# Entry into the second attention layer: order of a fill, a normalization, gathers and splits

## What was changed

One stack buffer's fill (kst of index 0, used by the third item) moves from the end of the last expert to just before the first item. For the first two items VectorE normalizes, and GpSimd computes only the power and signals it. The first two gathers get a semaphore of their own, so that the first half of the first combine can begin with its first tile. The combines of batches 1 to 3 have new places (that of batch 3 from T_C0 + 0.6 to T_C0 - 4, ahead of the first maximum), as has the gather of batch 3 (from T_C0 - 8.9 to T_C0 - 8.5). The query split of the second item moves behind the first two maxima, that of the third behind the last one, and the third item's transposes, keys and key split move back as well. No arithmetic changes but the engine of two normalizations.

```diff
 semaphores: + x_pow gat_first
 # TensorE
                 def queries(n):
-                    yield t0 - 13.4
+                    yield t0 - (13.4 if n != NA + 2 else 12.9)
...
-                    elif n in (1, NA + 1):
+                    elif n in (1, NA + 1, NA + 2):
                         pe.wait_ge(sm["q_split"], n)
...
                 def keys_values(n):
-                    yield t0 - 8.8 if n else -15
+                    yield t0 - (8.8 if n != NA + 2 else 7.95) if n else -15
 # ScalarE
-    *(high(n, "k", kv_start(n) - 8.1 if n else -14.5) for n in ITEMS)
+    *(high(n, "k", kv_start(n) - (8.1 if n != NA + 2 else 7.1) if n else -14.5) for n in ITEMS)
 # GpSimd
                     if a != SELF:
                         yield t0 - 17
                         gp.wait_ge(sm["xn_var"], n + 1 if n < B else n - B + 1)
-                        power(0)
-                        last = normed(hb(n), xb(n), 0)
-                        last.then_inc(sm["xn_ready"], 1)
+                        if n in (NA, NA + 1):
+                            power(0, sm["x_pow"])
+                        else:
+                            power(0)
+                            normed(hb(n), xb(n), 0).then_inc(sm["xn_ready"], 1)
...
                 def gather(b):
-                    yield T_E0 + E_STEP * NE + 2 + 0.5 * b if b < 2 else start_of(NA + b - 2) - 16.9
+                    yield T_E0 + E_STEP * NE + 2 + 0.5 * b if b < 2 else T_C0 - (16.9, 8.5)[b - 2] if b < 4 else start_of(NA + b - 2) - 16.9
...
-    .then_inc(sm[f"gat_ld{b % 4}"], 16)
+    .then_inc(sm["gat_first" if b + t == 0 else f"gat_ld{b % 4}"], 16)
 # VectorE
                 def second_stacks():
                     for e, j in ((2, 1), (3, 2), (6, 0)):
-                        yield expert_start(e) + 8
+                        yield expert_start(e) + 8 if e < 6 else T_C0 - 3
...
                 def queries(n):
-                        yield (-97, -25)[n] if n < 2 else t0 - 21.4
+                        yield (-97, -25)[n] if n < 2 else t0 - (19.35 if n == NA + 1 else 21.4)
...
+                    if n in (NA, NA + 1):
+                        yield t0 - (21 if n == NA else 17.2)
+                        dve.wait_ge(sm["x_pow"], n - NA + 1)
+                        for t in range(TB):
+                            last = dve.tensor_scalar(hb(n)[:, t, :], xb(n)[:, t, :], mv[0][:, t, 0:1], rstd[0][:, t:t + 1], ALU.subtract, ALU.mult)
+                        last.then_inc(sm["xn_ready"], 1)
                     yield t0 - 12.45
                     dve.wait_ge(sm["hT_hi_s"], n + 1)
                     low(hT_hi, hT_lo, G[0]).then_inc(sm["hT_ready"], 1)
-                    yield from split(n, "q", t0 - 9.4)
+                    yield from split(n, "q", t0 - (5.6 if n == NA + 1 else 8.3 if n == NA + 2 else 9.4))
...
                 def combine(b):
-                    yield start_of(NA + b) - 23.4
-                    dve.wait_ge(sm[f"gat_ld{b % 4}"], 64 * (b // 4 + 1))
+                    at = T_C0 - (23.4, 12.3, 7.4, 4)[b] if b < 4 else start_of(NA + b) - 23.4
+                    yield at
+                    if b == 0:
+                        dve.wait_ge(sm["gat_first"], 32)
+                        dve.scalar_tensor_tensor(xres[:, 0, :], gat[:, 0, 0, 0, :], wsel[:, 0, 0:1], xres[:, 0, :], ALU.mult, ALU.add)
+                    dve.wait_ge(sm[f"gat_ld{b % 4}"], 64 * (b // 4 + 1) - (0 if b % 4 else 32))
                     for r in range(2):
                         if r:
-                            yield start_of(NA + b) - 22.4
+                            yield at + (1 if b != 1 else 0.3)
                             dve.wait_ge(sm["comb_a"], b + 1)
                         for t in range(TB):
+                            if b == 0 and r == 0 and t == 0:
+                                continue
                             tile = TB * b + t
...
-    *(split(n, "k", kv_start(n) - 7.4 if n else -14.3) for n in ITEMS)
+    *(split(n, "k", kv_start(n) - (7.4 if n != NA + 2 else 6.4) if n else -14.3) for n in ITEMS)
```

More of the change, by code:

```diff
@@ L51 @@
     ew_ld0 ew_ld1 ew_ld2 ew_ld3 xe_ld0 xe_ld1 xT_ps xT_s efc1_ps erelu efc2_ps y_ready st_y0 st_y1 kst_one
-    gat_ld0 gat_ld1 gat_ld2 gat_ld3 comb_a comb_s xh_s score_s spread_s srow_ps onehot sel_ps selT_s ohT_ps ohT_s sig_t
+    x_pow gat_first gat_ld0 gat_ld1 gat_ld2 gat_ld3 comb_a comb_s xh_s score_s spread_s srow_ps onehot sel_ps selT_s ohT_ps ohT_s sig_t
     mfc1_ps mgelu mfc2_ps proc_s upd_ps x_out st_out dchain pchain bn_s rsum_s'''.split()
@@ L940, in mod @@
                         act.activation(mg[:, i % 2, m, :], T_PS[:, m * P:(m + 1) * P], ACT.Gelu_apprx_tanh, bias=b1c[:, m:m + 1]).then_inc(sm["mgelu"], 1)
-                side_by_side(setup(), mask_rows(), *(queries(n) for n in ITEMS), *(high(n, "k", kv_start(n) - 8.1 if n else -14.5) for n in ITEMS), *(attention(n) for n in ITEMS),
+                side_by_side(setup(), mask_rows(), *(queries(n) for n in ITEMS), *(high(n, "k", kv_start(n) - (8.1 if n != NA + 2 else 7.1) if n else -14.5) for n in ITEMS), *(attention(n) for n in ITEMS),
                              *(ffn(f) for f in range(B)), *(route(g) for g in range(len(GROUPS))), *(expert(e) for e in range(NE)),
@@ L1101, in gather @@
                             gp.indirect_dma_start(gat[:, b % 4, t, r, :], None, moe_out, bass.IndirectOffsetOnAxis(ap=slu[:, TB * b + t, r:r + 1], axis=0),
-                                                  bounds_check=NE * CAP, oob_is_err=False).then_inc(sm[f"gat_ld{b % 4}"], 16)
+                                                  bounds_check=NE * CAP, oob_is_err=False).then_inc(sm["gat_first" if b + t == 0 else f"gat_ld{b % 4}"], 16)
                 def mod(i):
@@ L1437, in _ @@
                 side_by_side(setup(), mask_rows(), first_weights(), second_stacks(), *(queries(n) for n in ITEMS),
-                             *(split(n, "k", kv_start(n) - 7.4 if n else -14.3) for n in ITEMS), *(values(n) for n in ITEMS),
+                             *(split(n, "k", kv_start(n) - (7.4 if n != NA + 2 else 6.4) if n else -14.3) for n in ITEMS), *(values(n) for n in ITEMS),
                              *(attention(n) for n in ITEMS), *(ffn(f) for f in range(B)), *(route(g) for g in range(len(GROUPS))),
```

## The program it belongs to

```python
# first layer, after its attention and feed-forward
x = x + _L0_xattn_ref(_layernorm(x), ctx_1024, mask, ...)
# mixture of experts: top 2 of 8, capacity 256 each, the eighth expert is the identity
x = x + _L0_ffn_ref(_layernorm(x), router_w, router_b, experts_inter, experts_out)
# second cross attention: 16 heads of 16, no mask
x = x + _L1_xattn_ref(_layernorm(x), ctx_1024, ctx_1024, W_q, b_q, W_k, b_k, W_v, b_v, W_o, b_o)
...
def _mha(Q, K, V, ...):
    q = (Q @ W_q.T + b_q).reshape(B, L, H, dk).transpose(0, 2, 1, 3)
    k = (K @ W_k.T + b_k).reshape(B, L, H, dk).transpose(0, 2, 1, 3)
    v = (V @ W_v.T + b_v).reshape(B, L, H, dk).transpose(0, 2, 1, 3)
    scores = jnp.einsum('bqhd,bkhd->bhqk', q, k) / scale
    attn = jax.nn.softmax(scores, axis=-1)
    out = jnp.einsum('bhqk,bkhd->bqhd', attn, v)
```

## The kernel as it stood

| | before |
|---|---|
| median of 3 runs | 928.17 us (926.31 to 931.82) |
| profiled execution, its own time | 926.6 us |
| its span | 924.9 us |
| busy TensorE / VectorE / ScalarE / GpSimd | 772.4 / 574.9 / 412.8 / 393.5 us |
| 560 to 600 us: TensorE busy | 38.63 of 40 us, granted clock 1.00 |
| 625 to 650 us: TensorE, VectorE, GpSimd busy | 5.10, 12.48, 21.34 of 25 us, clock 0.50 |
| 650 to 665 us: the same | 7.58, 7.62, 13.07 of 15 us, clock 0.50, DMA share 0.85 |
| 665 to 680 us: the same | 8.36, 11.89, 11.82 of 15 us, clock 0.73, DMA share 0.61 |
| 730 to 760 us: the same | 27.60, 29.01, 14.50 of 30 us, clock 1.00 |

### Its profile

How to read it: one execution, slowest core, us unless ns; L and a number is a source line. 1 busy time by engine, 2 the same in 40 slices (tenths; PEclk the granted TensorE clock), 3 DMA queues, 4 the chain that set the end, 5 groups by cost and what they waited for, 6 DMA issues and landing times.

```text
span 924.9 us, 16921 instructions
## 1 busy us (share of the span) xinstructions
PE 772.4 (84%) x6582; PEld 627.4 (68%) x6582; DVE 574.9 (62%) x1216; ACT 412.8 (45%) x679; POOL 393.5 (43%) x379
## 2 busy tenths in 40 slices
PE   5578999999999878999953999971568999779897
PEld 4455777777777656999852888861445667548896
DVE  6556887888888753778883013104667998745332
ACT  3135666666667666564510211110134666554232
POOL 8733375344344553636444220008864354123200
PEclk9669999999999999999985999995579999989999
DMA  8975778887788502301053543522885856500011
GB/s 186 175 103 90 125 107 116 119 115 97 98 123 107 84 3 92 115 2 41 18 197 102 176 145 58 120 68 68 137 118 71 123 82 88 54 1 8 16 35 35
DMA packets 77116, 83.72 MB, mean 91 GB/s; under 512 B 8910, under 2 KB 72397, under 8 KB 76992
## 3 DMA queue, kind: packets, MB, share of 16 engines
q1 hardware_dynamic: 73786, 76.44, 47.3%
q0 software_dynamic: 3072, 6.04, 2.8%
q10 hardware_dynamic: 178, 0.16, 0.1%
HBM read 36.70 MB, written 10.11 MB: 51 GB/s over the span
## 4 chain that ended last, share of the span: by engine, by line
PE 56%; DVE 15%; DMA 10%; SPq 7%; issue 5%; POOL 4%; ACT 3%; POOLq 0%; DVEq 0%; ACTq 0%
PE ps L185 7%; DVE nmax L1241 6%; PE ps L187 6%; PE ps L186 6%; PE ps L561 6%; SPq L405 6%; PE ps L720 6%; PE ps L734 5%; DMA kst<-mask_dram 5%; PE ps L623 4%; PE ps L583 3%; PE ps L773 3%; PE ps L783 3%; PE ps L209 3%; DMA qst<-q_parts 2%
## 5 line engine op out<-in xcount | busy, mean ns | idle before, releaser
L1241 DVE TENSOR_REDUCE nmax<-ps 128x4 f32<-128x1024 f32 x192 | 234.5, 1223 | 90.2 <-PE ps L561 88.5
L856 ACT ACTIVATE prob<-ps 128x1024 f32<-128x1024 f32 x192 | 196.3, 1023 | 77.3 <-PE ps L583 74.7
L1012 POOL TENSOR_TENSOR rstd<-var,half 128x2 f32<-128x2 f32 x56 | 44.9, 801 | 286.4 <-DVE var L1181 216.9
L561 PE MATMUL ps<-kst,qst 50*128 50x256 f32 (+1 forms) x768 | 100.6, 344 | 44.7 <-DVE nmax L1241 28.8
L561 PEld LDWEIGHTS ps<-kst,qst 50*128 50x128 f32 (+1 forms) x768 | 61.1, 197 | 90.7 <-DVE nmax L1241 57.9
L623 PE MATMUL ps<-prob,vext 128*32 128x256 f32 x1536 | 107.9, 400 | 0.6 <-ACT oext L869 0.6
L583 PE MATMUL ps<-qst,kst 51*128 51x256 f32 (+1 forms) x768 | 82.2, 292 | 16.6 <-ACT prob L856 10.1
L583 PEld LDWEIGHTS ps<-qst,kst 51*128 51x128 f32 (+1 forms) x768 | 61.2, 192 | 23.5 <-ACT prob L856 14.2
L1101 POOL DMA_INDIRECT gat<-moe_out,slu x32 | 35.7, 1116 | 72.4 <-DMA moe_out<-vext 63.8
L623 PEld LDWEIGHTS ps<-prob,vext 128*32 128x32 f32 x1536 | 41.3, 112 | 32.4 <-issue 4.3
L1020 POOL TENSOR_SCALAR hres<-xres,mv,rstd 128x256 f32<-128x256 f32 x48 | 59.2, 1240 | 2.6
(11 more groups left out here) (209 smaller groups left out, 2029.4 us busy)
## 6 DMA issues: line engine op xcount, KB each, us to landing
kst<-k_parts SPq DMA_DIRECT2D x144, 128.0 KB, 6.6
qst<-q_parts SPq DMA_DIRECT2D x144, 128.0 KB, 4.7
e_in<-in_ein SPq DMA_DIRECT2D x5, 1024.0 KB, 5.0
e_out<-in_eout SPq DMA_DIRECT2D x5, 1024.0 KB, 8.8
ctx_raw<-in_ctxT SPq DMA_DIRECT2D x16, 256.0 KB, 6.3
ew_in<-in_ein SPq DMA_DIRECT2D x2, 1024.0 KB, 5.9
ew_out<-in_eout SPq DMA_DIRECT2D x2, 1024.0 KB, 8.9
out<-xres SPq DMA_DIRECT2D x8, 256.0 KB, 2.1
```

Source lines behind the costliest of these rows:

```text
L561: last = pe.matmul(score_pair(n, p)[:, 512 * s + S * t:512 * s + S * (t + 1)], qst[j][a:b, p, t * P:(t + 1) * P], kst[j][a:b, p, :], start ...
L856: act.activation(probs[p % 4][:].rearrange("p i t s -> p (i t s)"), T_PS, ACT.Exp).then_inc(sm["exp_done"], 1)
L1241: dve.tensor_reduce(nmax[n % 2][:, :, :, p].rearrange("p t s -> p s t"), score_pair(n, p).rearrange("p (s t k) -> p s t k", s=2, t=TB), AX ...
```

## Timing with the edit

Faster: a run takes 0.54% less time than it did.

The changed kernel took 923.3 us, the kernel before 927.74 us beside it (medians). The ratio is 0.9946, with a 95% interval of 0.9922 to 0.9969: 4 to 5 us faster. One of the changed kernel's 20 executions took 1844.88 us, about twice the others, and is left out of the ratio. The profiled execution took 917.91 us, its span is 916.2 us; single executions of either kernel lie several us apart, so the spans are not compared as they stand. The profiles are compared from a common origin instead, the start of VectorE's last copy of the experts' output (L1386 before, L1394 after). Ahead of what was changed in a kernel, such times agree within about 0.1 us between kernels.

What follows compares the result with a forecast made beforehand. No engine is busy throughout; one chain from combine through normalization, queries and stack copy to the maximum row bounds it. Savings of 4 + 1.7 + 1 less 0.5, about 6 us, gave 922.0 us, range 916.0 to 928.5.

Steps and rivals of the forecast that it cites:

- The sum and the range: Whole kernel: 4 + 1.7 + 1 less 0.5, about 6 us saved, giving 922.0 us, range 916.0 to 928.5; faster 0.63.
- The front of the chain: First batch's combine: with VectorE's fill behind, one gather falls from 3.12 to about 1.0 us, power starts 2.0 us earlier.
- The normalization: Ahead of the first queries: GpSimd's 2.79 us become two VectorE operations of 0.87 us together, so 1.9 to 2.1 us go.
- The stack copy: First item's query copy into the stack: its last wait of 7.17 us stays as long, an estimate.
- The combine ahead of the first maximum: First item: one combine of 2 x 0.87 us goes into VectorE's wait for the stack with the fill, saving about 1.7 us.
- Splits and keys: First item's maximum row: third item's keys behind the transpose save about 1 us; splits between maxima give back 0.5 to 1.
- The strongest way to be slower: Ahead of the first maximum: VectorE waits for the fourth batch's gathers; if these land at about 655, the front's gain goes.
- the 933 us: Whole kernel's time if the fourth batch's gathers land late and the third item's key stack comes later; slower had 0.09.
- What hangs on the row: After the first item's maximum row: all that follows hangs on it, so the gain of about 6 us should reach the end.

## Afterwards

### Why the prediction was right, and which steps missed

**The main cause.** All times here are counted from the start of VectorE's copy of the last expert's output, and the first maximum row is the copy of the first item's row maxima, on which its exponentials wait. The changed kernel is 0.54% faster (ratio 0.9946, 0.9922 to 0.9969), and in the traces the chain to that row is 4.9 us shorter: the row is copied at 51.23 us instead of 56.09, and from the fourth to the sixth item's row the whole pipeline runs 6.6 to 6.7 us earlier. Neither half of the change does that. With the front alone (fill, normalization, first combines) the row came 1.91 us earlier, the fourth item's row 0.40 us earlier, and the time ratio was 1.0008 (0.9978 to 1.0038). With the order inside the items alone (fourth combine ahead, splits and keys behind) the first row came 1.81 us earlier, the fourth 0.23 us, and the ratio was 0.9995 (0.997 to 1.002). Together they give more than the sum at the first row, 4.9 us, because each removes what the other runs into. The item order needs the fourth batch's gathers early: without the front its first maximum waits until 40.13 us, and the copy of its maximum row, issued beside the last of the sixth batch's gathers, takes 3.73 us instead of 1.95 and lands no earlier than before. The front needs part of the item order: without any of it, VectorE's combine and split stand between the first maxima again and take back 1 us of the 2.9 us gained at the first maximum. In time one of the two parts was enough. The front with the splits and keys behind but the combine in its old place measured 0.994 (0.9909 to 0.9972), and the front with the combine ahead but splits and keys in their old places 0.996 (0.993 to 0.999).

**How far the first row tells the time.** The first row alone does not. The front alone and the changed kernel with the normalization put back on GpSimd reach it at 54.19 and 54.40 us, and their ratios are 1.0008 and 0.9967; the changed kernel with the fill put back reaches it at 51.32 and is at 0.9984. The fourth item's row orders the kernels nearly as the times do. It comes 0.23 us earlier than before with the item order alone, 0.40 with the front alone, 2.09 with the fill put back, 2.76 with the normalization put back, 3.03 with splits and keys put back, 3.14 with the combine put back, and 6.67 in the changed kernel, at ratios of 0.9995, 1.0008, 0.9984, 0.9967, 0.996, 0.994 and 0.9946. These are single executions, with the clock's share in them told below.

**The sum and the range.** The prediction summed 6 us and forecast 922.0 us, in a range from 916.0 to 928.5; the changed kernel took 923.3 us. The direction and the size held, but the sum came near in part by luck. Ahead of the first maximum it counted 4 us, and 1.65 came (39.18 to 37.53 us). From there to the first row it counted 2.2 us, and 3.21 came (16.91 to 13.70 us).

**The front of the chain.** It was said that the gather beside VectorE's fill would fall from 3.12 to about 1.0 us and that the power would start 2.0 us earlier. The gather took 1.18 us and the power started 1.96 us earlier. With only the fill put back the gather lasted 2.70 us again, so the fill is its cause. The Trainium skill, "Advanced Engine Details and Errata", section "VectorE Performance Modes", says that VectorE's second port to the local memory is shared with GpSimd, so that two-port VectorE instructions and GpSimd's block each other; the traces fit it, with 3.12 and 2.70 us for a gather beside the fill, each ending 1.15 to 1.16 us after it, and 1.18 us without it, though no run shows in which mode the fill works. But the term was counted in full and is worth nothing: with the fill put back, the first maximum started at 37.48 us instead of 37.53 and the maximum row came at 51.32 instead of 51.23. The fill was moved into the stretch in which VectorE now ends the wait before the first maximum, and costs there what it saved ahead.

**The normalization.** Moving the first two items' normalization to VectorE was forecast as 1.9 to 2.1 us on the way to the queries. The queries were indeed split 4.04 us earlier with fill and normalization together. With the normalization alone put back on GpSimd they were split 1.73 us later, and the first item's stack copy landed no later (34.57 us against 34.62). What it is worth comes by another route, and is more: GpSimd, relieved of two normalizations, issues the fourth batch's last gather at 27.28 us instead of 31.86, it lands at 33.90 instead of 35.93, and the combine ahead of the first maximum waits for exactly that: the first maximum starts 2.03 us earlier. With the normalization back on GpSimd the maximum row came 3.16 us later. The prediction missed that GpSimd's queue, not the queries, was the resource.

**The stack copy.** The copy of the first item's queries into the stack was assumed to stay as long. From the end of the split to landing it took 10.48 us before (37.52 - 27.04) and 11.62 us after (34.62 - 23.00); with the normalization on GpSimd it took 9.84 us. So 1.1 us of the 4.0 was given back at once.

**The combine ahead of the first maximum.** The fourth batch's combine, moved together with the fill into VectorE's wait ahead of the first maximum, was forecast to save 1.7 us. With only this combine put back, the first maximum started 2.32 us earlier and the maximum row came 1.55 us later: the term is right at the row, though the place was no free wait, as the 2.32 us show. In time that kernel was not slower (0.994, 0.9909 to 0.9972).

**Splits and keys.** About 1 us was forecast for the keys behind the maxima, less 0.5 to 1 us for the splits that still stand between them. With both put back the maximum row came 1.44 us later, so the net term, 0.5 us in the sum, was under-sized by about 1 us. With the old order the copy of the row stood behind the third item's query split, key projection and key activation again.

**The strongest way to be slower.** It said that VectorE would wait for the fourth batch's gathers ahead of the first maximum. It does: the chain that ended last now runs through them, and the first maximum starts 2.91 us after the copy landed (37.53 - 34.62), where it was 1.66 us. But the gathers did not land as late as before. Before, the last one was issued at 652.19 and landed 5.5 us later, at 657.7 on that trace and not at about 655 as the prediction has it, which is 38.5 us after the last expert's copy. In the changed kernel it was issued 6.68 us earlier and landed at 33.90 us, 4.6 us earlier, so the case did not come about. Nor did the 933 us show where they were late. With the item order alone they landed at 38.39 us and the kernel was the same as before. With the normalization put back on GpSimd they landed at 35.93 us and the first maximum started at 39.56, later than before's 39.18, and that kernel was still 0.33% faster than before.

**What hangs on the row.** It was said that the gain at the maximum row would reach the end. At the second item's row the changed kernel is 7.65 us ahead of the kernel before, at the third only 5.44. The stretch between those rows is the same work, at different granted clocks (the kernel before, then the changed one, then the changed one with the fill put back; the columns are the stretch, its length, busy us of TensorE, its weight loads, VectorE, ScalarE and GpSimd, the granted clock, DMA share and GB/s):

```profile
702.90:721.60 18.70, 15.67 (x165) 11.86 (x165) 16.56 (x30) 10.37 (x18) 7.64 (x8) 1.00 0.94 128
```

```profile
693.60:714.50 20.90, 18.07 (x164) 13.99 (x165) 16.59 (x30) 10.40 (x17) 10.29 (x10) 0.84 0.81 115
```

```profile
702.10:727.30 25.20, 22.45 (x164) 17.23 (x165) 16.57 (x30) 10.49 (x18) 10.44 (x10) 0.66 0.69 96
```

The same 164 or 165 matmuls keep TensorE busy for 15.67 us at the full 2.4 GHz and for 22.45 us where 1.2 GHz was granted for two thirds of the stretch, and the stretch grows from 18.7 to 25.2 us. The kernel with the front alone lost 5.1 us in this way in its profiled execution (23.80 us at 0.71). Ahead of it TensorE had had long waits in all of them. Over 145 executions (58 of the kernel before, 19 of the changed one, 10 to 12 of each other) the mean granted clock was lower for two kernels, 0.9154 with the front alone and 0.9151 with the fill put back, against 0.9179 before and 0.9192 after; each is about as far from before as its 95% uncertainty (0.0025 and 0.0024). Along a straight line fitted through all of them, 0.01 of mean clock goes with 5.2 us, and at equal clock the front alone would be 2.3 us faster than before (plus or minus 1.5), the item order alone 0.4 (1.4), the changed kernel 4.1 (1.2). So part of what the front alone gained on the chain may have been spent on a lower clock. Why these two kernels and not the others get the longer half-clock stretches stays open; no run varied the clock by itself. Open as well is why the combine put back costs 1.55 us at the first row and nothing in time. Its profiled execution had the full clock in the stretch above (18.70 us at 1.00, where the changed kernel took 20.90 at 0.84) and so got back 2.2 of the 4.56 us that it was behind at the second row, but one execution does not show that this holds for all.

### What to carry to other kernels

When work is moved from one engine to another, ask what waits behind it in the first engine's queue: here the normalization's own 2 us on the way to the queries did not reach the end of their copy, and what it gave, 2.0 us at the first maximum, came through gathers that GpSimd could issue 4.6 us and that landed 2.0 us earlier. A fill or a combine moved into a wait is free only until it ends the wait itself, and then it costs its length at the new place. A gain at an early mark is not yet a gain in time: compare later marks too, and the granted clock between them. Two reorderings that each measure as nothing can be worth 0.5% together, so test them alone and together before dropping either.

### What the runs showed of the hardware

- The two 8 KB copies of a maximum row into the stack took 1.95 us from its last issue to landing, 2.20 to 2.35 us when the last of four gathers by GpSimd had been issued 0.10 to 0.46 us before them, and 3.73 us when they were issued during that gather. That the gathers are the cause was not shown by taking them away.
- VectorE's 0.87 us pair of combines stretched to 2.12 us in the kernel with the front alone and to 2.44 us in that with the combine put back; in both, GpSimd was at elementwise work beside it (in the first, a cast from 657.04 and a subtraction of 1.33 us from 657.76, beside the combine from 657.25; in the second, a subtraction from 657.43 and an addition from 658.66, beside the combine from 657.94).
- A gather by GpSimd that met VectorE's 1.76 us fill took 3.12, 2.70 and 1.89 us in three kernels, against 0.99 to 1.18 us without the fill, and ended 1.16, 1.15 and 1.15 us after the fill each time.
- The fill of 2048 columns shows 0.38 us of idle ahead of its 1.76 us, and the fill of 1024 columns 0.16 us ahead of its 0.91: with that idle they take VectorE 2.14 and 1.07 us, in proportion to their size.
- In two profiled executions of kernels that agree from the first maximum to the second item's maximum row within 0.15 us, the next stretch took 20.9 and 25.2 us, by granted clocks of 0.84 and 0.66.
